# Spreading a scan's decays over the partitions: matrix products or transfers through DRAM

### What does this kernel compute?

```python
# layer 0, for each of b = 2 sequences of s = 1024 steps, each step a 32 x 32 matrix
xn = _ln(x, g_ssm, b_ssm)
dt = softplus(einsum('bsrc,c->bsr', xn, w_dt) + b_dt)    # one number for each step and row r
cs = cumsum(dt * -exp(log_A), axis=1)
M = where(tmask, exp(cs[:, :, None, :] - cs[:, None, :, :]), 0.0)
ssm_out = einsum('btjr,bjrc->btrc', M, xn) + x             # the scan h[t] = decay[t, r] * h[t-1] + xn[t]
fn = _ln(ssm_out, g_ffn, b_ffn).reshape(b, s, 1024)
h = gelu(fn @ W1 + bb1)                                    # 1024 -> 4096
x = ssm_out + (h @ W2 + bb2)                               # 4096 -> 1024
# layer 1: three products with Wt, Wp, Wg, sums over a whole sequence, a product with Wz, a norm, + x
```

### Which lines change?

For batch 1 the decays are no longer split and no longer spread by products. ScalarE computes them once, in float32; four transfers write them to a DRAM tensor of 32 rows by 1024 steps; and four transfers for each tile read one row each into 32 partitions of one of two SBUF buffers, which the scan of batch 1 reads. The buffers lie where the split decays of batch 1 lay. Batch 0 stays as it was. The second load of the 0/1 matrix, its cast, and the second clearing of the decay buffers fall away. Some semaphores are merged, with the same waits.

```diff
+    decays1 = nc.dram_tensor("decays1", (D, S), F32).ap()
+    decay_b = [at(f"decay_b{i}", (32 + 4 * i) * K, [P, S]) for i in range(2)]
...
 # SyncE, in step s
-                    if s == DT_AT - 1:
-                        sp.wait_ge(sem["x1t_done"], ST)
-                        sp.dma_start(spread_in[:].rearrange("r k p -> r (k p)"), spread).then_inc(sem["spread_in"], 16)
+                    if s == DT_AT + 8:
+                        sp.wait_ge(sem["decay1_ready"], 1)
+                        for j in range(4):
+                            sp.dma_start(decays1[:, j * S // 4:(j + 1) * S // 4], dec[j * D:(j + 1) * D, 0, :])\
+                                .then_inc(sem["decay1_out"], 16)
                     for k in range(KT):
+                        if s == (DT_AT + 9 + k if k < 2 else BC_AT + K_STEP * (k - 2) + 2):
+                            if k == 0:
+                                sp.wait_ge(sem["decay1_out"], 64)
+                                sp.wait_ge(sem["c12_ready"], EARLY)
+                            elif k >= 2:
+                                sp.wait_ge(sem["scanned"], KT + k - 1)
+                            for i in range(RPT):
+                                sp.dma_start(decay_b[k % 2][i * D:(i + 1) * D, :],
+                                             decays1[RPT * k + i, :].partition_broadcast(D)).then_inc(decay_in[k % 2], 16)
                         if s == (BC_AT - 4 if k == 0 else BC_AT + K_STEP * (k - 1) + 4):
                             if k:
                                 sp.wait_ge(sem["radd_done"], RADDS + k)
                             else:
-                                sp.wait_ge(sem["spread_ready"], 2)
+                                sp.wait_ge(sem["x1t_done"], ST)
...
 # GpSimd, in step s
-                if s == DT_AT + 2:
-                    pool.wait_ge(sem["c12_ready"], EARLY)
-                    clear_decay()
...
 # ScalarE, decays(b)
-                nc.scalar.activation(dec[:, 0, :], dec[:, 1, :], ACT.Exp, scale=drow[:, 3:4])
-                act.wait_ge(sem["decay_zero"], 2 * (b + 1))
+                i = nc.scalar.activation(dec[:, 0, :], dec[:, 1, :], ACT.Exp, scale=drow[:, 3:4])
+                if b:
+                    i.then_inc(sem["decay1_ready"], 1)
+                    return
+                act.wait_ge(sem["decay_zero"], 2)
...
 # VectorE, scan(b, k)
-                dve.wait_ge(sem["bc_done"], KT * b + k + 1)
+                if b:
+                    dve.wait_ge(decay_in[k % 2], 16 * RPT * (k // 2 + 1))
+                else:
+                    dve.wait_ge(sem["bc_done"], k + 1)
                 h = (hs, hs1)[b][:, k, :]
-                nc.vector.tensor_tensor_scan(h, C[:, 0:2, :].rearrange("p a c -> p (a c)") if b else flat(pair(A, k)), h, 0.0,
+                nc.vector.tensor_tensor_scan(h, decay_b[k % 2][:] if b else flat(pair(A, k)), h, 0.0,
                                              ALU.mult, ALU.add).then_inc(sem["scanned"], 1)
...
 # VectorE, of_batch1(s)
-                if s == DT_AT + 1:
-                    spread_cast(1)
...
-                if s == DT_AT + 8:
-                    decay_split(1)
...
 # TensorE, of_batch1(u)
                 for k in range(KT):
-                    if u == BC_AT + K_STEP * k:
-                        spread_decay(1, k)
                     if u == BC_AT + K_STEP * k + 2:
                         scan_back(1, k)
```

More of the change, by code:

```diff
@@ L233, in build @@
             "spilled1", "spilled2", "out_done",
-            "ones_ready", "drow_ready", "negA_ready", "dtw_ready", "spread_ready", "alpha_ready",
+            "ones_ready", "drow_ready", "dtw_ready", "spread_ready", "alpha_ready",
             "rows_ready", "stats", "ve_ready", "rstd_ready", "nmr_ready", "norm_ready", "x_norm_act",
@@ L239, in build @@
             "tr_done", "xnT_ready", "xnT_dve", "dt_done", "relu_ready", "abs_ready", "exp_ready", "log_ready",
-            "sp_ready", "decay_zero", "decay_hi_ready", "decay_ready", "bc_done", "scanned", "back_done",
+            "sp_ready", "decay_zero", "decay1_ready", "decay1_out", "decay_hi_ready", "decay_ready", "bc_done", "scanned", "back_done",
             "back_copied", "radd_done", "radd_pool", "x1t_done", "x1t_taken", "fn1_tr", "fn1_parts",
@@ L250, in build @@
             "w2h_ready", "w2l_ready", "h2h_ready", "h2l_ready", "f2_done", "f2_added", "u_added",
-            "v_ready", "dve_v",
+            "v_ready",
             "x1_hi", "x1_split", "l1_hi", "l1_ready", "tileA",
@@ L255, in build @@
             "t_used", "y_parts", "y_split",
-            "z_ready", "z_stats", "zmv_ready", "mu_done", "zw_ready", "var_done", "zve_ready", "zrstd_ready",
-            "zscale_ready", "zbias_ready", "zn_ready", "add_dve", "add_pool", "dve_c"):
+            "z_ready", "z_stats", "zmv_ready", "z_means", "zw_ready", "zve_ready", "zrstd_ready",
+            "zbias_ready", "zn_ready", "add_dve", "add_pool", "dve_c"):
         sem[n] = nc.alloc_semaphore(n)
@@ L270, in build @@
     acc_in = [nc.alloc_semaphore(f"acc_in{i}") for i in range(4)]
+    decay_in = [nc.alloc_semaphore(f"decay_in{i}") for i in range(2)]
     zr_in = [nc.alloc_semaphore(f"zr_in{i}") for i in range(2)]
@@ L774, in _ @@
             act.wait_ge(sem["drow_ready"], 1)
-            nc.scalar.activation(drow[:, 3:4], drow[:, 1:2], ACT.Copy, scale=-1.0).then_inc(sem["negA_ready"], 1)
-            act.wait_ge(sem["negA_ready"], 1)
+            nc.scalar.activation(drow[:, 3:4], drow[:, 1:2], ACT.Copy, scale=-1.0).then_inc(sem["drow_ready"], 1)
+            act.wait_ge(sem["drow_ready"], 2)
             act.wait_ge(sem["ones_ready"], 2)
@@ L1026, in softplus, with decay_split, spread_cast @@
                 nc.vector.tensor_tensor(dec[:, 1, :], dec[:, 1, :], dec[:, 0, :], ALU.add).then_inc(sem["sp_ready"], 1)
-            def decay_split(b):
-                dve.wait_ge(sem["decay_zero"], 2 * (b + 1))
+            def decay_split():
+                dve.wait_ge(sem["decay_zero"], 2)
                 for j in range(4):
                     cut = (slice(j * D, (j + 1) * D), slice(j * S // 4, (j + 1) * S // 4))
-                    dve.wait_ge(sem["decay_hi_ready"], 4 * b + j + 1)
+                    dve.wait_ge(sem["decay_hi_ready"], j + 1)
                     nc.vector.tensor_tensor(decay_lo[cut], dec[cut[0], 0, :], decay_hi[cut].bitcast(F32), ALU.subtract)\
                         .then_inc(sem["decay_ready"], 1)
-            def spread_cast(b):
-                dve.wait_ge(sem["spread_in"], 16 * (b + 1))
+            def spread_cast():
+                dve.wait_ge(sem["spread_in"], 16)
                 nc.vector.tensor_copy(spread_s[:], spread_in[:]).then_inc(sem["spread_ready"], 1)
             softplus(0)
-            spread_cast(0)
-            decay_split(0)
+            spread_cast()
+            decay_split()
             def scan(b, k):
-                dve.wait_ge(sem["bc_done"], KT * b + k + 1)
+                if b:
+                    dve.wait_ge(decay_in[k % 2], 16 * RPT * (k // 2 + 1))
+                else:
+                    dve.wait_ge(sem["bc_done"], k + 1)
                 h = (hs, hs1)[b][:, k, :]
-                nc.vector.tensor_tensor_scan(h, C[:, 0:2, :].rearrange("p a c -> p (a c)") if b else flat(pair(A, k)), h, 0.0,
+                nc.vector.tensor_tensor_scan(h, decay_b[k % 2][:] if b else flat(pair(A, k)), h, 0.0,
                                              ALU.mult, ALU.add).then_inc(sem["scanned"], 1)
@@ L1295, in right_sums @@
                     return
-                v[0] += 1
-                i.then_inc(sem["dve_v"], 1)
-                dve.wait_ge(sem["dve_v"], v[0])
+                link(i)
                 i = nc.vector.tensor_tensor(t[QA][:], t[QB][:], t[QA][:], ALU.add)
@@ L1302, in right_sums @@
                     return
-                v[0] += 1
-                i.then_inc(sem["dve_v"], 1)
-                dve.wait_ge(sem["dve_v"], v[0])
+                link(i)
                 nc.vector.tensor_tensor(t[QC][:], t[QC][:], t[QA][:], ALU.subtract).then_inc(sem["v_ready"], 1)
-            v = [0]
             def take(n, st):
@@ L1399, in _ @@
                 dve.wait_ge(sem["zmv_ready"], b + 1)
-                dve.wait_ge(sem["mu_done"], b + 1)
+                dve.wait_ge(sem["z_means"], 2 * b + 1)
                 link(nc.vector.tensor_scalar(zmv[:, 2:3], C[:, 1, 0:1], 1.0 / P, None, ALU.mult))
@@ L1404, in _ @@
                 nc.vector.tensor_tensor(zw[:, 0:1], zmv[:, 4:5], zmv[:, 1:2], ALU.add).then_inc(sem["zw_ready"], 1)
-                dve.wait_ge(sem["var_done"], b + 1)
+                dve.wait_ge(sem["z_means"], 2 * b + 2)
                 nc.vector.tensor_scalar(zw[:, 2:3], C[:, 1, 8:9], 1.0 / P, LN_EPS, ALU.mult, ALU.add)\
@@ L1408, in _ @@
                 dve.wait_ge(sem["zrstd_ready"], b + 1)
-                nc.vector.tensor_scalar(zscale[:], col[:, C_GN:C_GN + ST], zw[:, 3:4], None, ALU.mult)\
-                    .then_inc(sem["zscale_ready"], 1)
```

(14 more changed lines are left out.)

### What did one profiled run look like?

How to read it: one execution, slowest core, us unless ns; L and a number is a source line. 1 busy time by engine, 2 the same in 40 slices (tenths; PEclk the granted TensorE clock), 3 DMA queues, 4 the chain that set the end, 5 groups by cost and what they waited for, 6 DMA issues and landing times.

```text
span 1722.7 us, 19644 instructions
## 1 busy us (share of the span) xinstructions
PE 1654.5 (96%) x7500; PEld 1359.8 (79%) x7500; DVE 1018.9 (59%) x1383; ACT 653.7 (38%) x968; POOL 217.8 (13%) x175
## 2 busy tenths in 40 slices
PE   4599999999999999999999999999999999999995
PEld 2487878888878888888888888888888888888884
DVE  4988767777987777763438654436677212431234
ACT  4385653366533334332222322223322112433233
POOL 2300000020000000002212023200000221226220
PEclk9799999999999999999999999999999999999998
DMA  6234435531386677786567765458688111116212
GB/s 262 98 117 146 171 110 166 185 121 63 133 305 244 229 262 263 246 304 208 180 208 257 252 193 189 147 153 281 203 300 277 37 49 49 49 62 214 65 40 98
DMA packets 113884, 298.80 MB, mean 173 GB/s; under 512 B 11648, under 2 KB 28160, under 8 KB 113792
## 3 DMA queue, kind: packets, MB, share of 16 engines
q1 hardware_dynamic: 113264, 297.55, 50.7%
q10 hardware_dynamic: 528, 0.00, 0.0%
HBM read 217.82 MB, written 79.69 MB: 173 GB/s over the span
## 4 chain that ended last, share of the span: by engine, by line
PE 90%; DVE 5%; issue 2%; ACT 2%; POOL 1%; DMA 0%; DVEq 0%; SPq 0%; POOLq 0%; ACTq 0%
PE A L1422 22%; PE A L1424 21%; PE A L1423 21%; PE C L1424 7%; PE C L1422 7%; PE C L1423 7%; DVE st L987 1%; DVE hs L1049 1%; PE C L1447 1%; PE C L1440 1%; PE C L1494 0%; DVE xz L1000 0%; DVE wr_l L1124 0%; PE C L1478 0%; PE C L1559 0%
## 5 line engine op out<-in xcount | busy, mean ns | idle before, releaser
L1422 PE MATMUL A<-act_h,wr_h 128*128 128x512 f32 x788 | 310.4, 394 | 6.1 <-DVE stage L1223 2.9
L1424 PE MATMUL A<-act_h,wr_l 128*128 128x512 f32 x788 | 307.7, 390 | 0.0
L1423 PE MATMUL A<-act_l,wr_h 128*128 128x512 f32 x788 | 307.3, 390 | 0.0
L726 ACT ACTIVATE w_h<-wq 128x512 fp32r<-128x512 f32 x112 | 71.0, 634 | 412.5 <-PE C L1424 329.3
L713 ACT ACTIVATE wr_h<-raw 128x512 fp32r<-128x512 f32 x216 | 135.6, 630 | 220.6 <-PE A L1424 138.9
L1131 DVE TENSOR_TENSOR w_l<-wq,w_h 128x512 fp32r<-128x512 f32 x112 | 77.7, 694 | 220.0 <-ACT w_h L726 220.0
L1124 DVE TENSOR_TENSOR wr_l<-raw,wr_h 128x512 fp32r<-128x512 f32 x216 | 148.5, 688 | 74.0 <-ACT wr_h L713 72.5
L1422 PEld LDWEIGHTS A<-act_h,wr_h 128*128 128x128 f32 x788 | 148.4, 188 | 39.5 <-DVE stage L1223 3.3
L1422 PE MATMUL A<-w_h,hr_h 128*128 128x512 f32 x448 | 174.5, 389 | 0.7 <-DVE acc L1330 0.7
L1424 PE MATMUL A<-w_h,hr_l 128*128 128x512 f32 x448 | 174.3, 389 | 0.0
L1423 PE MATMUL A<-w_l,hr_h 128*128 128x512 f32 x448 | 174.3, 389 | 0.0
(11 more groups left out here) (197 smaller groups left out, 2504.6 us busy)
## 6 DMA issues: line engine op xcount, KB each, us to landing
h_raw<-left SPq DMA_DIRECT2D x112, 512.0 KB, 4.6
wq<-w SPq DMA_DIRECT2D x224, 256.0 KB, 3.1
raw<-slabs SPq DMA_DIRECT2D x96, 512.0 KB, 3.7
left<-stage SPq DMA_DIRECT2D x58, 512.0 KB, 3.8
a<-left SPq DMA_DIRECT2D x32, 512.0 KB, 7.2
left<-a SPq DMA_DIRECT2D x32, 512.0 KB, 6.8
left<-sa SPq DMA_DIRECT2D x16, 512.0 KB, 2.6
acc<-x_mid SPq DMA_DIRECT2D x16, 512.0 KB, 4.8
```

Of the source, the lines that this page charges most:

```text
L726: nc.scalar.activation(w2_h[:, u % RING, :], wq[u % 2][W_FROM[p]][:], ACT.Copy).then_inc(sem["w2h_ready"], 1)
L1422: nc.tensor.matmul(dst, hi, rhs_hi, start=first, stop=False, skip_group_check=onto)
L1423: nc.tensor.matmul(dst, hi, rhs_lo, start=False, stop=False, skip_group_check=onto)
L1424: return nc.tensor.matmul(dst, lo, rhs_hi, start=False, stop=last, skip_group_check=onto)
```

### What were the times without the change?

| what | value |
| --- | --- |
| median of three runs | 1724.56 us |
| the profiled execution, its own time | 1724.55 us |
| its span | 1722.7 us |
| TensorE products, busy | 1654.5 us (96%) |
| VectorE busy | 1018.9 us (59%) |
| ScalarE busy | 653.7 us (38%) |
| GpSimd busy | 217.8 us (13%) |
| mean granted clock of TensorE | 0.989 |
| chain that ended last | TensorE 90%, VectorE 5% |

### What was expected?

TensorE was taken to bound steps 43 to 83 of the first product. 7.2 + 0.4 - 1.0 - 0.4 = 6.2 us off 1724.56 gave 1718.3 us, between 1715.8 and 1722.0.

### What happened to the run time?

Change in run time: -0.25%.

The changed kernel takes 1719.21 us, the median of seven runs (1717.93 to 1722.77), against 1724.56 us before (1723.78 to 1725.84): a ratio of 0.9975, with a 95% interval of 0.9963 to 0.9986. The kernel is 5.35 us shorter; forecast were 6.2 us. The seven runs lie 4.8 us apart, those of before 2.1 us.

The account below looks back on a forecast made before the run.

Parts of the forecast that it names:

- A removed product is worth its pitch of 0.227 us: In steps 43 to 83, four spreading products a tile hold TensorE 0.90 us; removing them saves 7.2 us.
- Less work on ScalarE and VectorE ahead of the first tile: Just ahead of the first tile TensorE stood 0.32 us for VectorE's late weight; dropping the decay split saves 0.4 us.
- Scans that no longer end in time: Second tile's scan slack, 0.55 us, is under 0.90 us, giving back 0.4 to 0.9 us; 1.0 us over all tiles.
- The first tile's transfers land within about 1 us of the scan: First tile's store, then load, queued behind a store of results, lands within about 1 us; costs 0.4 us.
- Later tiles are loaded seven steps ahead and are hidden: Tiles 2 to 7 load some 20 us ahead, against 2.7 to 6.0 us landing for 512 KB, so hidden.
- if they were not, or if the residuals came late: Rival: 4 MB more delays scans or residuals, then weights; eight tiles cost 12 us, about 1729 us; slower 0.05.

### Why was the prediction right in its direction and came near in its size?

The main cause: TensorE bounds this stretch, and leaving out 32 products of 0.227 us each frees 7.2 us of it; part of that is given back, nearly all at the first tile of the scan, because its decays come through DRAM too late. With the first tile's transfers moved up in SyncE's order, and nothing else changed, the kernel took 1717.39 us against 1724.54 us before on the same chip, 7.15 us less; as changed it took 1721.14 us on that chip, 3.40 us less than before, and 1719.21 us in the first comparison, 5.35 us less.

- "A removed product is worth its pitch of 0.227 us, not its duration of 0.39 us; eight tiles give 7.2 us." Held: between the second and the last tile the period fell from 12.70 to 11.80 us a tile, 0.90 us each, in every trace with transfers, those of the edited kernels too. By the durations, 32 x 0.39, it would have been 12.5 us.
- "Less work on ScalarE and VectorE ahead of the first tile is worth 0.4 us." Held in size, with 0.6 us: from the small products that the decay rows come from to the first of the four spreading products, or to the product now in their place, it took 20.22 us where it had taken 20.80.
- "Scans that no longer end in time cost 1.0 us in all." Too large by half. Of the seven tiles behind the first only the second tile's transposes waited, 0.27 us by the records and 0.4 to 0.5 us from start to start (12.2 to 12.3 us from the first to the second tile's transposes where the clock held, 11.80 us between later ones).
- "The first tile's transfers land within about 1 us of the scan and cost 0.4 us." This step failed. VectorE waited 3.64 us for them and TensorE 2.00 us, 2.1 us from start to start; in one of the two traces of the changed kernel the clock then fell to 1.2 GHz, which cost 1.6 us more (13.87 us from the first to the second tile, against 12.28 us where it held), and the forecast had no term for the clock. The landing times alone do not account for it: 11.0 us passed from the decays' being computed to their being spread, of which 3.0 us were SyncE held up by an earlier store of results that was not yet ready, 2.2 us the issuing of four small stores, and only the rest the landing of a store and a load one after the other and the issuing of the loads. Moving these transfers ahead of the stores of results took away TensorE's whole wait.
- "Later tiles are loaded seven steps ahead and are hidden; if they were not, or if the residuals came late, the kernel would end at about 1729 us." Held: no scan but the first waited for its decays. The 4 MB more raised the DMA share of the stretch from 0.56 to 0.76. VectorE then waited 1.1 us in all for the residuals of two tiles, for which it had not waited before, but TensorE did not wait behind it.

With these sizes the sum is 7.2 + 0.6 - 0.5 - 2.1 = 5.2 us where the clock held, and 1.6 us less where it fell; in the two traces of the changed kernel the stretch from those small products to the last tile's transposes is 5.23 and 3.54 us shorter than before. The forecast of 6.2 us came near the measured 5.35 us partly by luck: the scans and the lighter preparation turned out 0.7 us better together than forecast, and the first tile 1.7 to 3.3 us worse. That the wait is the loss, and not a sign of something else, was tested from both sides: with the loads of the first tile held back until TensorE waited 4.05 us, the kernel took 1724.70 us, as long as before the change. With nine products of no use put into the wait it took 1719.55 us, with the clock steady behind them; since the clock also held in one of the two traces without them, that the nine products are what kept it up is not shown.

The wider spread of the runs after the change has the clock as one cause: two executions with waits of 2.00 and 1.92 us differed in that stretch by 1.7 us, of which 1.6 us lie behind the wait, where the clock fell in one, and their spans by 2.2 us. What decides in a given execution whether it falls was not found. The rest of the spread, waits near the end of the kernel among it, was not followed up.

The Trainium skill, page "TensorE: Matmul & The Clock Gate", section "HAM oscillation — how this bites in real kernels", tells of a kernel in which waits of some 3 to 5 us for transfers break up a product: TensorE is put back to its lower clock and the next products start slow. The traces agree, with 0.50 granted behind the wait of 4.05 us; here 0.50 was granted behind a shorter wait as well, of 2.00 us, and 1.00 behind one of 1.92 us.

### What carries over to other kernels?

When work is moved from a bound engine to transfers, price the first use apart from the steady state: later tiles can be loaded ahead, the first has no lead, and its path is every wait and every issue in the queue of the engine that starts the transfers, not the landing times alone. Put the transfers that a chain waits for ahead of stores that are themselves still waiting for their data. A removed product is worth the pitch of its neighbours, and a wait of TensorE can cost much of its length once more in a lower clock (1.6 us behind a wait of 2.0 us, in one of two executions).

### What had not been expected of the hardware

A wait of about 2 us was followed by 1.2 GHz in one execution and by 2.4 GHz in another of the same kernel, and the first of these waits was the longer one by only 0.08 us. Near 485 us, where TensorE waits for a piece of VectorE's in every trace, the clock fell behind it in two of six (waits of 1.8 us, 0.83 over 10 us) and held in four (waits of 0.7 to 1.7 us). Issuing was dear as well: four stores of 32 KB took SyncE 2.16 us, and eight loads of 128 KB 3.85 us, about half a microsecond each, as much as a store of 512 KB took to issue beside them (0.34 to 0.42 us) or more.
